# Windowed talking-heads attention with weights multiplied beforehand and 49-column token strips

### What does this kernel compute?

```python
# height 16, KERNEL 5 (2 lines back, 2 ahead; those ahead are masked), d = 64, h = 16, dim = 128
q, k, v = split(x @ w_qkv)                 # each 16 heads x 64
q = q * d ** -0.5
kw, vw = windows of 16-token lines of k, v, with the first token (bos) put in front
sim  = einsum('bhnid,bhnjd->bhnij', qw, kw), masked where key is later than query
attn = softmax(sim)
attn = einsum('gh,bhnij->bgnij', w_th, attn)      # heads mixed
out  = einsum('bhnij,bhnjd->bhnid', attn, vw)     # token 0 takes v of token 0
x = x + out @ w_out + b_out
```

### What was edited?

Queries are projected with Wq Wk^T (128 x 128 for each head), so the tokens themselves serve as keys; the mixed weights are applied to the tokens themselves, and the result goes through Wv Wo (128 x 128 for each head) straight to the output. Both products are made on the chip during `ffn1`'s first turn; for them `ffn1` gives up two of its seven PSUM banks. Tokens are laid out as one strip of 49 columns (bos and 3 lines) for each line, padded to 64, so that two strips fill 128 partitions. The clearing of the wide tiles goes, and so does a scaling of the query weights on ScalarE in `att0`. The outputs of a turn are issued in the next turn, and the first scores of a turn in the turn before.

```diff
 def ffn1(...):
-    N, E, BANKS = 4, 8, 7
+    N, E, BANKS = 4, 8, 5 if clipped else 7
 (ScalarE, first turn)
-    cleared_by(act, g, clear[0], 0, 4)
+    fold_back(0)
+    fold_back(1)
     half.x_in(act, nxt)
-    cleared_by(act, g, clear[0], 1, 4)
-    cleared_by(act, g, clear[0], 2, 4)
+    fold_back(2)
+    fold_back(3)
 (TensorE, first turn)
     product(t, e)
+    if e in (0, 1):
+        fold(e)
+    if e in (5, 6):
+        fold(e - 3)
+def fold_products(pe, g, banks, r):
+    left, right, out, c = fold_operands(g, r)
+    for j in range(4):
+        for half in range(2):
+            rows = slice(64 * half, 64 * half + 64)
+            last = pe.matmul(banks[half][:, j * P:(j + 1) * P], left[rows, 4 * c + j, :], right[rows, 4 * c + j, :], start=True, stop=True)
+    return last
+def fold_in(act, g, banks, r, folded):      # two 128x512 copies from PSUM
...
 def att1(...):
+    def queries(t, ws):       # ws: 8 in all, two heads each; ScalarE copies 128x512 each
...
+        for m in range(2):
+            last = pe.matmul(q_b[w % 2][:, m * S:(m + 1) * S], g["fold_qk"][:, 2 * w + m, :], xT[:, t % 2, :, KEYS - 16:KEYS], start=True, stop=True)
+    def windows(t, half):
...
+        for m in range(4):
+            last = pe.transpose(window_b[:, m * P:(m + 1) * P], xT[:, t % 2, 2 * (4 * half + m):2 * (4 * half + m) + 2, :].rearrange("p r k -> p (r k)"), c("ident"))
+    def scores(n):
...
+        for u in range(U):
+            line, part = 4 * b + 2 * (u // 4) + u % 2, u // 2 % 2
+            for four in range(4):
+                last = pe.matmul(score_b[32 * four:32 * four + 32, u * KEYS:(u + 1) * KEYS],
+                                 qx[:, 2 * line + part, 4 * four:4 * four + 4, :].rearrange("p h i -> p (h i)"),
+                                 xT[:, t % 2, line, 0:KEYS], start=True, stop=True)
+    def mixing(n):
...
+        for m in range(PAIRS):     # 4
+            last = pe.matmul(mix_b[:, m * P:(m + 1) * P], prob[:, n % 2, m, :, :].rearrange("p r k -> p (r k)"),
+                             g["mix"][:, :, :].rearrange("p g i -> p (g i)"), start=True, stop=True)
+    def weigh(n):
...
+        for y in range(2):
+            for r in range(2):
+                rows = slice(ROOM * r, ROOM * r + KEYS)
+                last = pe.matmul(a_b[r][:, y * S:(y + 1) * S], xw[rows, 2 * b + y, :],
+                                 mixed[rows, n % 2, 2 * y:2 * y + 2, :].rearrange("p w c -> p (w c)"), start=True, stop=True)
+    def outputs(t, k):
...
+        for h in range(H):        # 16
+            last = pe.matmul(out_ps[:, k * P:(k + 1) * P], aT[:, h, k * P:(k + 1) * P], g["fold_vo"][:, h, :], start=(h == 0), stop=(h == H - 1))
+    def turn(t, nxt):         # TensorE
+        for b in range(B):
+            n = t * B + b
+            if b < B - 1:
+                scores(n + 1)
+            if n >= 1:
+                weigh(n - 1)
+            if b == 0:
+                windows(t, 1)
+            if t >= 1 and b < N:
+                outputs(t - 1, b)
+            if nxt is not None:
+                if b == 1:
+                    pe.wait_ge(xw_ready.sem, xw_ready.at(t, 2))
+                    turn_tokens(pe, g, ln, turned, s["xT_ps"], nxt)
+                if b == 2:
+                    queries(nxt, range(0, 4))
+                if b == 3:
+                    queries(nxt, range(4, 8))
+                    windows(nxt, 0)
+                    scores(n + 1)
...
+            mixing(n)
 (VectorE, in each block n: back(n) at b == 0; then front(n + 1), weighed_in(n - 1), back(n + 1))
+    front: mask, maximum        back: sum, reciprocal, divide        weighed_in: half of the 128x1024 copy out of a_b
```

More of the change, by code:

```diff
@@ L750, in last_weights, with fold_operands, expert_product @@
     act.copy(g["pick"][:, :], pick_wide[:, :])
-def cleared_by(act, g, a, n, pieces):
-    cols = a.shape[1] // pieces
-    act.activation(a[:, n * cols:(n + 1) * cols], g["c"]("rank8")[:, 0:1].broadcast_to([P, cols]), ACT.Copy, scale=0.0)
+def fold_operands(g, r):
+    kind, c = divmod(r, 2)
+    raw = g["wqkv1"]
+    left, right = ((raw[:, 0, :, :], raw[:, 1, :, :]), (raw[:, 2, :, :], g["wout1"]))[kind]
+    return left, right, (g["fold_qk"], g["fold_vo"])[kind], c
+def fold_products(pe, g, banks, r):
[6 more added lines that the diff above has]
+def fold_in(act, g, banks, r, folded):
+    left, right, out, c = fold_operands(g, r)
+    dst = out[:, 8 * c:8 * c + 8, :].rearrange("p (j two) o -> p j two o", two=2)
+    for half in range(2):
+        act.activation(dst[:, :, half, :], banks[half][:, :].rearrange("p (j o) -> p j o", o=P), ACT.Copy,
+                       scale=64 ** -0.5 if r < 2 else 1.0).then_inc(folded.sem, 1)
 EXPERT_BANKS = (3, 4, 5, 2, 6, 7, 1)
-def expert_product(pe, g, t, e):
-    bank = g["bank"][EXPERT_BANKS[(t * 8 + e) % len(EXPERT_BANKS)]]
+def expert_product(pe, g, t, e, banks):
+    bank = g["bank"][EXPERT_BANKS[(t * 8 + e) % banks]]
     for k in range(4):
@@ L2635, in mask, with front @@
[L2635 to L2641, removed]
+                def front(n):
+                    dve.wait_ge(score_ps.sem, n + 1)
+                    if n >= 2:
+                        dve.wait_ge(moved_ready.sem, n - 1)
+                    dve.tensor_tensor(masked[:, n % 2, :, :], score_b[:, 0:U * KEYS].rearrange("p (u k) -> p u k", k=KEYS),
+                                      window[:, min(n % B, 1), :, :], ALU.add).then_inc(masked_ready.sem, 1)
+                    dve.wait_ge(masked_ready.sem, n + 1)
+                    if n >= 1:
+                        dve.wait_ge(moved_ready.sem, n)
+                    dve.tensor_reduce(low[:, :], masked[:, n % 2, :, :], AX.X, ALU.max, negate=True).then_inc(low_ready.sem, 1)
@@ new lines, in back @@
+                def back(n):
+                    ch = Chain(dve, chain, n)
+                    dve.wait_ge(exped.sem, n + 1)
+                    ch.did(dve.tensor_reduce(total[:, :], ex[:, :, :], AX.X, ALU.add))
+                    ch.settle()
+                    ch.did(dve.reciprocal(total[:, :], total[:, :]))
+                    ch.settle()
+                    ch.end()
+                    if n >= 2:
+                        dve.wait_ge(mix_ps.sem, n - 1)
+                    dve.tensor_tensor(prob[:, n % 2, :, :, 0:KEYS].rearrange("p s r k -> p (s r) k"), ex[:, :, :],
+                                      total[:, :].unsqueeze(2).broadcast_to([P, U, KEYS]), ALU.mult).then_inc(prob_ready.sem, 1)
@@ new lines, in weighed_in, with add_out @@
+                def weighed_in(n):
+                    dve.wait_ge(a_ps.sem, n + 1)
+                    if n % B == B - 1:
+                        dve.tensor_copy(aT[:, :, 0], a_b[1][:, 384:512].rearrange("p (h i) -> p h i", i=8)[:, :, 7])
+                    dve.tensor_copy(*weighed_block(n, 1)).then_inc(a_dve.sem, 1)
+                def add_out(t):
+                    dve.wait_ge(s["out_ps"].sem, s["out_ps"].at(t, 1))
+                    dve.wait_ge(s["biased"].sem, s["biased"].at(t, 1))
+                    x = x_tiles(g, t, N)
+                    dve.tensor_tensor(x, out_ps.rearrange("p (k d) -> p k d", d=P), x, ALU.add).then_inc(s["added"].sem, 1)
@@ L2667, in turn @@
+                        if b == 2 and t >= 1:
+                            add_out(t - 1)
+                        if b == B - 1 and nxt is not None:
+                            front(n + 1)
                         if nxt is None and side is not None:
@@ L2669, in turn @@
                             side.vector(dve, 2 * b + 1)
-                    if nxt is not None:
-                        queries_in(nxt)
-                    dve.wait_ge(s["out_ps"].sem, s["out_ps"].at(t, 1))
-                    dve.wait_ge(s["biased"].sem, s["biased"].at(t, 1))
-                    x = x_tiles(g, t, N)
-                    ch.did(dve.tensor_tensor(x, out_ps.rearrange("p (k d) -> p k d", d=P), x, ALU.add))
-                    ch.settle()
-                    ch.end()
-                queries_in(0)
+                dve.memset(prob[:, :, :, :, :], 0.0).then_inc(s["prob_cleared"].sem, 1)
+                dve.wait_ge(s["prob_cleared"].sem, 1)
+                front(0)
                 each_turn(dve, NB, turn)
+                weighed_in(BLOCKS - 1)
+                add_out(NB - 1)
             @block.gpsimd
@@ L2733, in turn, with weighed_in, mixed_in @@
+                def weighed_in(n):
+                    act.wait_ge(a_ps.sem, n + 1)
+                    act.copy(*weighed_block(n, 0)).then_inc(a_act.sem, 1)
+                def mixed_in(n):
+                    act.wait_ge(mix_ps.sem, n + 1)
+                    act.copy(mixed[:, n % 2, :, :], mix_b[:, :].rearrange("p (s c) -> p s c", s=PAIRS)).then_inc(mixed_ready.sem, 1)
                 def turn(t, nxt):
-                    values_in(t, 0)
-                    exponentials(t, 0)
                     for b in range(B):
-                        if nxt is not None and b == 3:
-                            queries_in(nxt, (0, 1))
```

(186 more changed lines are left out.)

210 lines of the change are left out of this document (87 added, 123 removed).

### What did one profiled run look like?

How to read it: one execution, slowest core, us unless ns; L and a number is a source line. 1 busy time by engine, 2 the same in 40 slices (tenths; PEclk the granted TensorE clock), 3 DMA queues, 4 the chain that set the end, 5 groups by cost and what they waited for, 6 DMA issues and landing times. The chain is left out here.

```text
span 751.5 us, 16502 instructions; the slowest of 8 cores (742.0 to 751.5 us)
## 1 busy us (share of the span) xinstructions
PE 642.1 (85%) x6744; PEld 436.4 (58%) x6744; DVE 463.5 (62%) x1083; ACT 315.8 (42%) x664; POOL 223.8 (30%) x199
## 2 busy tenths in 40 slices
PE   3899999878789898989795988779898769798887
PEld 2676767657377676766682555545454425444444
DVE  5776667638243544434287764466755578988965
ACT  1366656524335252534121322313223458576541
POOL 2223070001010101111023342013313558888550
PEclk9899999868999999999797999979999879999999
DMA  6800000010000000000000000000000233333100
GB/s 173 261 2 2 2 2 3 1 43 1 0 3 2 3 2 3 3 3 3 2 1 0 1 0 1 0 1 2 0 1 0 81 109 99 102 111 112 64 2 28
DMA packets 16235, 23.07 MB, mean 31 GB/s; under 512 B 1776, under 2 KB 12400, under 8 KB 16032
## 3 DMA queue, kind: packets, MB, share of 16 engines
q1 hardware_dynamic: 14320, 21.11, 9.3%
q10 hardware_dynamic: 1840, 0.92, 0.4%
HBM read 18.35 MB, written 3.67 MB: 29 GB/s over the span
## 5 line engine op out<-in xcount | busy, mean ns | idle before, releaser
L2419 POOL TENSOR_TENSOR att_w_fix<-att_miss,att_w 128x512 f32<-128x512 f32 x48 | 65.8, 1386 | 28.0 <-DVE att_w L2376 28.0
L1683 ACT ACTIVATE att_prob<-bank,att_low 128x256 f32<-128x256 f32 x128 | 50.1, 475 | 14.7 <-DVE att_low L1533 11.8
L2690 POOL TENSOR_TENSOR att_moved<-att_masked,att_low 128x408 f32<-128x408 f32 x16 | 13.9, 868 | 141.0 <-DVE att_low L2641 141.0
L2095 PE MATMUL bank<-att_q_rows,att_k_rows 72*128 72x256 bf16 x256 | 39.3, 285 | 17.7 <-DVE att_miss L2365 9.8
L1533 DVE TENSOR_REDUCE att_low<-bank 128x4 f32<-128x1024 f32 x32 | 39.1, 1222 | 23.9 <-PE bank L1774 23.8
L2095 PEld LDWEIGHTS bank<-att_q_rows,att_k_rows 72*128 72x128 bf16 x256 | 22.1, 100 | 38.9 <-issue 16.2
L1768 PE MATMUL bank<-att_k,att_q_heads 64*64 64x256 f32 x512 | 40.2, 389 | 1.4 <-DVE att_q_steps L1491 0.7
L2062 ACT ACTIVATE att_inv<-bank 128x512 f32<-128x512 f32 x64 | 34.8, 597 | 12.5 <-PE bank L2095 12.5
L2824 PE MATMUL bank<-mix,prob_spread 128*102 128x128 f32 x256 | 32.7, 282 | 7.8 <-DVE prob_spread L2661 7.8
L2233 ACT ACTIVATE att_th<-bank 128x512 f32<-128x512 f32 x24 | 14.3, 596 | 59.6 <-PE bank L2304 52.7
L2633 DVE COPY att_v<-bank 102x512 f32<-102x512 f32 x16 | 11.1, 691 | 43.7 <-PE bank L2801 43.7
(11 more groups left out here) (415 smaller groups left out, 1517.0 us busy)
## 6 DMA issues: line engine op xcount, KB each, us to landing
att_q_rows<-parts_dram SPq DMA_DIRECT2D x48, 96.0 KB
att_k_rows<-parts_dram SPq DMA_DIRECT2D x48, 96.0 KB
parts_dram<-att_parts SPq DMA_DIRECT2D x7, 384.0 KB, 2.8
wqkv<-in_L_attn_w_qkv_dram SPq DMA_DIRECT2D x1, 1536.0 KB, 11.4
const<-in_const_dram SPq DMA_DIRECT2D x1, 588.0 KB, 5.6
wd<-in_L_ffn_Wd_dram SPq DMA_DIRECT2D x1, 576.0 KB, 7.9
ffn_raw_int<-in_ffn_w_dram SPq DMA_DIRECT2D x1, 576.0 KB, 4.3
x_all<-in_L_attn_x_dram ACTq DMA_DIRECT2D x2, 256.0 KB, 4.7
```

What stands on the lines that cost most here:

```text
L1683: last = act.activation(prob[:, u % 2, two, half, :], unit_b[u % 2][:, half, two, :], ACT.Exp, bias=low[:, u % 2, 2 * half + two:2 * half ...
L2095: last = pe.matmul(banks[e][:, j * S:(j + 1) * S], k_rows[:, kind, 2 * p + e, j * P:(j + 1) * P], q_rows[:, kind, 2 * p + e, :], start=Tru ...
L2419: pool.tensor_tensor(flat(w_fix[:, place % 4]), miss[:, n % 4, :], flat(w[:, n % 6]), ALU.mult).then_inc(w_pool.sem, 1)
```

### What were the times without the change?

| | |
|---|---|
| time, three runs (us) | 756.86 median, 753.13, 826.74 |
| profiled execution: span of the slowest core | 751.5 us (cores 742.0 to 751.5) |
| mean granted TensorE clock of that core | 0.932 |
| busy: TensorE, weight loads, VectorE, ScalarE, GpSimd | 642.1, 436.4, 463.5, 315.8, 223.8 us |
| `ffn1` ahead of the attention, first product to the last sum | 162.3 to 189.5 us, granted clock 0.80 from 157 to 192 us |
| attention: first transpose; first scores; last mixing's weight loads | 190.7; 206.6; before 362 us |
| one block's softmax, mean ns: mask L2638, maximum L2641, subtract L2690, exp L2731, sum L2653, reciprocal L2655, divide L2661 | 580, 578, 868, 545, 571, 203, 583 |
| ScalarE copy of a 128x512 PSUM tile (L2760) | 596 ns |

### What happened to the run time?

New time over old: 0.9553, so faster.

The changed kernel took 721.42 us (median of 4 runs, 717.35 to 721.77) against 757.64 us (median of 4) before: ratio 0.9553, 95% interval 0.9521 to 0.9586, faster by 4.5%. The profiled execution spans 719.9 us on its slowest core, 751.5 before.

What follows compares the result with a forecast made beforehand. The prediction took TensorE's matmul time to bound the attention: 44 us gained there (some 180 to 136), less 6 for the folds in `ffn1`, net 38 off 756.9, or 719 us, range 704 to 738.

Steps and rivals of the forecast that it cites:

- Matmul time a turn, 40 us before and 28 to 32 after: Attention: TensorE's matmuls fall from about 40 us a turn to 28 to 32, 8 to 12 less.
- The open question: Attention, weighing: 32 instructions of 256 columns cost 8 us, or 4 if both halves of the rows run side by side.
- TensorE stays the bound where blocks hold 6.5 to 7.5 us: Attention: softmax takes some 4.3 us a block with handovers, matmuls 6.5 to 7.5, except in blocks without queries or outputs.
- VectorE has room: Whole change: ScalarE and VectorE were said to have room; VectorE was busy 18.96 of 42 us a turn before.
- 44 us were put down for the attention: Attention stage: from some 180 us before to 136 after, a gain of 44.
- The stage at 136 us: Attention stage, some 180 us before (16 to the first scores, four turns of 41), was put at 136.
- forecast's terms: Attention: start 16 to about 12 us, turns 28 to 32, about 25 where queries or outputs are missing, end output grows 4.
- The folds cost 6 us: `ffn1`: 64 instructions at 0.117 us make 7.5 us of TensorE in a turn with some idle time; 6 charged.
- Clock as the way to a slower kernel: Attention: waits for softmax and PSUM copies drop the clock to 0.80, making some 120 us of matmuls 30 us longer.
- The 765 us of that way: Whole kernel: weighing not overlapping (16 us), low clock (30 us) and folds at full 9 us give about 765, not faster.

### Why was the prediction right?

The forecast was 719 us, with a range of 704 to 738; 721.4 us were measured, 36 less than before (34 by the ratio of 0.9553) against 38 forecast. The main cause is the one it named: TensorE bounds the attention, and the change takes matmul time out of it. From the first scores to the stage's end TensorE was busy 150.7 us before and 111.9 after, and the length fell from 167.2 to 131.1. It was shown by putting work back: with scores and mixing issued twice (25.3 us of TensorE) in a variant whose outputs do not wait, the attention grew by 23.6 us. Had the softmax set the pace, only the doubled scores would have shown, 11 us at most.

- *Matmul time a turn, 40 us before and 28 to 32 after.* Right, at its lower end: from start to start in the changed kernel's trace, 3.3 us of scores, 3.9 of mixing, 7.3 of outputs, 7.6 of queries, 4.3 of weighing and 1.3 of transposes make 27.7 at full clock. The open question, whether the two halves of the rows (49 used in each) run side by side when tokens are weighed, was decided by the trace: 8 instructions of 256 columns took 1.13 us in weighing, while in queries 16 took 3.92. This agrees with the Trainium skill, "TensorEngine Tiling (Array Packing)", Theoretical Speedup, which gives up to twice the speed where the contraction is at most 64; here it was about 1.8 (0.236 us an instruction from start to start in queries, 0.133 in weighing).
- *TensorE stays the bound where blocks hold 6.5 to 7.5 us.* True, but the two middle turns took 33.5 us each (core 5), not 28 to 32: TensorE stood idle 2.2 us before a turn's first outputs, because VectorE came to the copy of the last block only after the sum, divide, mask and maximum of other blocks (copy at 306.48 us, outputs at 307.26, weighing done at 304.5), and in two of three turns the first outputs then ran partly at 1.2 GHz (5.4 us instead of 3.8). That VectorE has room, as the forecast said, holds for its busy time (15 of 34 us), not for its order. With that one copy moved ahead the attention shrank by 8.8 us, to 135.1. This is the step that was off: 44 us were put down for the attention, and 39 came (35 on the slowest core). Without the wait it was 48.
- *The stage at 136 us.* Partly luck. The terms given for it, 12 us to the first scores, a first and a last turn of 25, two turns of 28 to 32 and 4 more for the outputs at the end, make 122 to 130, not 136. Read on core 5 from the first scores of each turn to those of the next (us):

  | | to first scores | turn 1 | turn 2 | turn 3 | turn 4 | last outputs | sum |
  |---|---|---|---|---|---|---|---|
  | forecast's terms | 12 | 25 | 28 to 32 | 28 to 32 | 25 | 4 | 122 to 130 |
  | changed kernel | 12.8 | 29.1 | 33.5 | 33.5 | 26.2 | 8.8 | 143.9 |
  | with the copy moved ahead | 12.9 | 29.1 | 30.0 | 30.0 | 24.3 | 8.9 | 135.2 |

  With the wait gone the middle turns are as forecast. The first turn was put 4 us too short: TensorE waits 5.5 us in it for the softmax and the copies around it, as no outputs lie beside its first blocks, and 16 query instructions behind that took 5.41 us instead of 3.92. The last turn and the outputs behind it were put at 29 us together and took 33.2 even without the wait. The 136 held some 10 us that no term stands for, and they happened to cover these two.
- *The folds cost 6 us.* The mis-sized term. The 64 instructions took 5.3 us instead of 7.5; at full clock 16 of them took 1.10 us, 0.07 us each against 0.114 for output instructions on all 128 rows, as they too work on two halves of 64 rows. `ffn1` grew by 2.4 us (28.7 to 31.1; by 3.9 on the slowest cores). And leaving them out gave no faster kernel: `ffn1` got its 2.4 us back, and the attention took 148.8 us instead of 143.9 at a lower clock. The two stages together took 175.0 us with folds and 177.5 without, so no net cost shows. That kernel also had its banks back and other numbers in its weights, so what exactly moved the clock is not shown.
- *The order across turns* had no term of its own in the sum, only the overlap that it assumed. With the outputs back in their own turn the attention took 156.4 us, 12.5 more: about a third of the gain rests on outputs being there to fill the first two blocks of a turn, which have no queries beside them and otherwise wait 1.0 and 1.9 us.
- *Clock as the way to a slower kernel.* It came only in part: the attention's granted clock was 0.94 (0.91 on the slowest core) against 0.96 before, not 0.80. The 765 us of that way charged 9 us for folds worked out at 7.5, and 16 for weighing that does not overlap, of which the 28 to 32 us a turn already held a part.

The two errors, 5 us too much for the attention and 3.6 too much charged for the folds, nearly cancel; the total is closer than its terms, and that too is luck. What stays open is the split of the rest: removing keys and values against doubling queries and outputs was not run by itself, only counted in the trace (50.2 us gone, 33.4 come).

### What carries over to other kernels?

When one engine fills a stage, price a rewrite by that engine's time alone, from rows of the same shape; add up the turns one by one, as the first and the last differ from the rest; then walk the other engines' program order once at every seam between turns, for a copy queued behind an unrelated block's work can cost more than the copy. When work is taken out or put in, expect part of it to vanish into waits: the same 25.3 us showed as 15.9 with such a wait beside it and as 23.6 without. Work moved to the next turn pays where it lies beside a latency chain that has nothing else to cover it.

### What did the runs show of the hardware?

- Less matmul work went with a lower clock. Without the folds the granted clock in `ffn1` was 0.82 or 0.83 on all eight cores, as in the kernel before, against 0.94 on seven of eight with them; and the attention behind it, with as many matmuls of the same shapes, took 148.8 us against 143.9; on core 5 its last 64 output instructions took 8.85 us instead of 7.38. A low clock in `ffn1` does not by itself bring one behind it: the kernel before had 0.82 there and 0.96 in its attention. The changed kernel's slowest core had 0.85 in `ffn1` and an attention of 147.9 us, but a core with 0.85 in the kernel with its outputs in their own turn had an attention of 155.2 us, shorter than the median of 156.4. Why the clock falls at one place or on one core and not on another is open.
- The Trainium skill, "TensorE: Matmul & The Clock Gate", What's actually happening, says that the throttled level is the default and activity releases it. The stretch from the first clearing to the first scores agrees (core 5): in the changed kernel TensorE waits 4.9 us just ahead of it and 2.2 us in it, and the granted clock is 0.75; in the kernel before the two waits were 2.7 and 0.8 us, and the clock was 0.89.
- More matmul work went with a higher clock: with scores and mixing issued twice it was 1.00 instead of 0.96 from the first scores on, and the busy time grew by 21.4 us for 25.3 us of work.
- Float32 matmuls of 49 columns into four groups of 32 rows of the output (the scores) went through at 13 ns an instruction (64 in 0.83 us from one start to the next group's), and issued twice in a row at 12 (128 in 1.53), while the rows give each a duration of 208 ns: for such groups only the start-to-start time is a price.
